# One pipelined block for the end of graph attention, and a routing projection woven into the first feed-forward steps

## What was changed

Skip projection, division, gelu, sum with Z and statistics become one block without barriers. X comes back in five pieces inside it; Z is written straight by ScalarE and transposed from there, so VectorE no longer copies it; the bias of the skip term becomes a product with a row of ones on TensorE; the sum with Z moves from GpSimd to VectorE, and of the sums with X every second one does. The loops are unrolled. The routing projection loses its own stage: its first two blocks go ahead of the first feed-forward step, the other 24 between the products of the first two steps; ScalarE copies the transposed blocks straight into r_zt_all. The routing weights leave behind step 1 (they left ahead of step 0), and the first product for ties moves from ahead of step 8 to ahead of step 9.

```diff
@@ -2156,13 +2156,6 @@
                         step(i)
                     dve.wait_ge(product, SLOTS)
             q_ph.close()
-            with ExitStack() as ph:
-                block = ph.enter_context(nc.Block())
-
-                @block.sync
-                def _(sp):
-                    sp.dma_start(X[:, :, :], rows(x2_d)).then_inc(x_in, 16)
-                    sp.wait_ge(x_in, 80)
             recycle()
...
-            project("skip", Z, KC, [(aw_skip, D)], lambda dve, b, po, chain, at: nc.vector.tensor_tensor(
-                skip[:, bass.ds(b, 1), :], po[:, 0:D].unsqueeze(1), ab_skip[:, :].unsqueeze(1), ALU.add), 0,
-                norm_of=X, meanwhile=route_loads)
...
+                zt = ph.enter_context(nc.sbuf_tensor("f_zt", [P, 2, KC, P], F32))
+                pt = [ph.enter_context(nc.psum_tensor(f"f_pt{k}", [P, KC, P], F32)) for k in range(2)]
+                po = [ph.enter_context(nc.psum_tensor(f"f_po{k}", [P, 512], F32)) for k in range(2)]
+                EDGES = [0, 2, 7, 12, 18, BLOCKS]
+                x_back = [sem(f"f_x_back{c}") for c in range(len(EDGES) - 1)]
...
+                @block.sync
+                def _(sp):
+                    for c in range(len(EDGES) - 1):
+                        sp.dma_start(X[:, EDGES[c]:EDGES[c + 1], :], rows(x2_d, EDGES[c + 1])[:, EDGES[c]:EDGES[c + 1], :])\
+                            .then_inc(x_back[c], 16)
+                    load_broadcast(sp, gamma[:, :], a["L1_gnn_gamma"], route_in)
+                    load_broadcast(sp, beta[:, :], a["L1_gnn_beta"], route_in)
...
+                @block.tensor
+                def _(pe):
+                    def turn(b):
+                        if b >= BLOCKS:
+                            return
+                        pe.wait_ge(z_set, b + 1)
+                        wait_count(pe, zt_set, b - 1)
+                        for c in range(KC):
+                            last = nc.tensor.transpose(pt[b % 2][:, c, :], Z[:, b, c * P:(c + 1) * P], ident[:, :])
+                        last.then_inc(z_turned, 1)
+
+                    turn(0)
+                    turn(1)
+                    for b in range(BLOCKS):
+                        pe.wait_ge(zt_set, b + 1)
+                        wait_count(pe, out_set, b - 1)
+                        nc.tensor.matmul(po[b % 2][:, 0:D], ones[0:1, :], ab_skip[0:1, :], start=True, stop=False)
+                        for c in range(KC):
+                            last = nc.tensor.matmul(po[b % 2][:, 0:D], zt[:, b % 2, c, :], aw_skip[:, c, :], start=False,
+                                                    stop=(c == KC - 1))
+                        last.then_inc(product, 1)
+                        turn(b + 2)
+
+                @block.scalar
+                def _(act):
+                    def normed(b):
+                        act.wait_ge(x_back[chunk_of(b)], 16)
+                        nc.scalar.activation(Z[:, b:b + 1, :], X[:, b:b + 1, :], ACT.Identity, scale=scale[:, b:b + 1],
+                                             bias=shift[:, b:b + 1]).then_inc(z_set, 1)
+
+                    def copy_turned(b):
+                        act.wait_ge(z_turned, b + 1)
+                        wait_count(act, product, b - 1)
+                        nc.scalar.activation(zt[:, b % 2, :, :], pt[b % 2][:, :, :], ACT.Copy).then_inc(zt_set, 1)
+
+                    def gelu(b):
+                        act.wait_ge(out_set, b + 1)
+                        nc.scalar.activation(skip[:, b:b + 1, :], skip[:, b:b + 1, :], ACT.Gelu).then_inc(gelu_set, 1)
+                    normed(0)
+                    normed(1)
+                    for b in range(BLOCKS):
+                        copy_turned(b)
+                        if b + 2 < BLOCKS:
+                            normed(b + 2)
+                        if b >= 2:
+                            gelu(b - 2)
+                    gelu(BLOCKS - 2)
+                    gelu(BLOCKS - 1)
+                    act.wait_ge(var_set, 1)
+                    nc.scalar.activation(stat[:, :], stat[:, :], ACT.Sqrt).then_inc(root_set, 1)
+                    act.wait_ge(ends_ready, 1)
+                    for b in range(BLOCKS):
+                        nc.scalar.activation(skip[:, b:b + 1, :], skip[:, b:b + 1, :], ACT.Identity, scale=scale[:, b:b + 1],
+                                             bias=shift[:, b:b + 1]).then_inc(applied, 1)
+                    act.wait_ge(var_x, 1)
+                    nc.scalar.activation(stat[:, :], stat[:, :], ACT.Sqrt).then_inc(root_x, 1)
...
 
                     def divide(b):
-                        values = by_block[:, one(b), :].rearrange("p o (n d) -> p (o n) d", d=HD + 1)[:, :, 0:HD]
-                        nc.vector.tensor_tensor(values, values, den[:, one(b), :].rearrange("p o n -> p (o n)")
+                        nc.vector.tensor_tensor(values(b), values(b), den[:, b:b + 1, :].rearrange("p o n -> p (o n)")
                                                 .unsqueeze(2).broadcast_to([P, HEADS, HD]), ALU.mult).then_inc(divided, 1)
 
                     def add_skip(b):
                         dve.wait_ge(divided, b + 1)
-                        nc.vector.tensor_tensor(
-                            skip[:, one(b), :].rearrange("p o (n d) -> p (o n) d", d=HD),
-                            skip[:, one(b), :].rearrange("p o (n d) -> p (o n) d", d=HD),
-                            by_block[:, one(b), :].rearrange("p o (n d) -> p (o n) d", d=HD + 1)[:, :, 0:HD], ALU.add)\
-                            .then_inc(out_set, 1)
+                        dve.wait_ge(product, b + 1)
+                        nc.vector.tensor_tensor(skip[:, b:b + 1, :].rearrange("p o (n d) -> p (o n) d", d=HD), values(b),
+                                                po[b % 2][:, 0:D].rearrange("p (n d) -> p n d", d=HD), ALU.add).then_inc(out_set, 1)
+
+                    def add_z(b):
+                        dve.wait_ge(gelu_set, b + 1)
+                        nc.vector.tensor_tensor(skip[:, b:b + 1, :], skip[:, b:b + 1, :], Z[:, b:b + 1, :], ALU.add)\
+                            .then_inc(y_set, 1)
...
 
+                    def add_x(b):
+                        dve.wait_ge(scaled, b + 1)
+                        dve.wait_ge(shifted, b + 1)
+                        nc.vector.tensor_tensor(X[:, b:b + 1, :], X[:, b:b + 1, :], skip[:, b:b + 1, :], ALU.add)\
+                            .then_inc(x_dve, 1)
...
-                    passes(divide, add_skip, look)
+                    divide(0)
+                    divide(1)
+                    for b in range(BLOCKS + 5):
+                        if b < BLOCKS:
+                            add_skip(b)
+                        if b + 2 < BLOCKS:
+                            divide(b + 2)
+                        if 0 <= b - 4 < BLOCKS:
+                            add_z(b - 4)
+                        if 0 <= b - 5 < BLOCKS:
+                            look(b - 5)
                     dve.wait_ge(seen, BLOCKS)
                     norm_ends(dve, Chain(dve, n_chain), var_set, root_set)
-                    nc.vector.sem_inc(may_add, 1)
-                    for b in range(2 * LAG):
-                        times_gamma(b)
...
+                        if b < BLOCKS:
+                            times_gamma(b)
+                        if 0 <= b - 1 < BLOCKS and (b - 1) % 2:
+                            add_x(b - 1)
+                        if 0 <= b - 3:
+                            look_x(b - 3)
                     dve.wait_ge(seen_x, BLOCKS)
                     norm_ends(dve, Chain(dve, n_chain_x), var_x, root_x)
...
                 def _(pool):
-                    with pool.Fori(0, BLOCKS) as b:
-                        pool.wait_ge(gelu_set, b + 1)
-                        nc.gpsimd.tensor_tensor(skip[:, one(b), :], skip[:, one(b), :], Z[:, one(b), :], ALU.add)\
-                            .then_inc(y_set, 1)
-
-                        nc.gpsimd.tensor_tensor(X[:, one(b), :], X[:, one(b), :], beta[:, :].unsqueeze(1), ALU.add)\
+                    pool.wait_ge(route_in, 16 * 8)
+                    for b in range(BLOCKS):
+                        pool.wait_ge(z_set, b + 1)
+                        nc.gpsimd.tensor_tensor(X[:, b:b + 1, :], X[:, b:b + 1, :], beta[:, :].unsqueeze(1), ALU.add)\
                             .then_inc(shifted, 1)
-                    with pool.Fori(0, BLOCKS) as b:
+                    for b in range(0, BLOCKS, 2):
                         pool.wait_ge(shifted, b + 1)
                         pool.wait_ge(scaled, b + 1)
-                        nc.gpsimd.tensor_tensor(X[:, one(b), :], X[:, one(b), :], skip[:, one(b), :], ALU.add)\
-                            .then_inc(x_set, 1)
+                        nc.gpsimd.tensor_tensor(X[:, b:b + 1, :], X[:, b:b + 1, :], skip[:, b:b + 1, :], ALU.add)\
+                            .then_inc(x_pool, 1)
...
             every = sb("r_every", [P, NODES])
```

(170 more changed lines are left out.)

## The computation

```python
def _layernorm(x, axis=-1, eps=1e-05):
    ...
# x: (3125, 256) nodes, src and dst: (50000,) edges, dst sorted
x = x + _L0_gnn_ref(_layernorm(x, axis=-1), ...)               # two graph convolutions
x = x + _L0_ffn_ref(_layernorm(x, axis=-1)[None], ...)[0]      # top 2 of 8 experts
x = x + _L1_gnn_ref(_layernorm(x, axis=-1), ...)               # attention over edges, below
x = x + _L1_ffn_ref(_layernorm(x, axis=-1)[None], ...)[0]      # routed feed-forward, below

def _gnn_layer(x, edge_index, ...):
    ...
    agg = jax.ops.segment_sum(attn[:, :, None] * v[src], dst, num_segments=n)
    out = agg.reshape(n, HID) + (x @ Wskip + bskip)
    h = jax.nn.gelu(out, approximate=False)
    y = x + h
    mu = jnp.mean(y, axis=-1, keepdims=True)
    var = jnp.var(y, axis=-1, keepdims=True)
    return (y - mu) / jnp.sqrt(var + 1e-05) * gamma + beta

def _L1_ffn_ref(x, attention_mask, wr, br, w1, b1, w2, b2):
    weights = (jnp.einsum('bsd,do->bso', x, wr) + br)[..., 0]
    k = max(1, int(CAPACITY * s))
    kk = k - 1 if k > 1 else 1
    _, idx = jax.lax.top_k(weights, k)
    sel_idx = idx[:, :kk]
    sel = jnp.take_along_axis(x, sel_idx[:, :, None], axis=1)
    h = jax.nn.gelu(jnp.einsum('bkd,dh->bkh', sel, w1) + b1)
    y = jnp.einsum('bkh,hd->bkd', h, w2) + b2
    w_sel = jnp.take_along_axis(weights, sel_idx, axis=1)
    y = y * w_sel[..., None]
    ...
    return processed + x
```

## The kernel as it stood

| what | before |
|---|---|
| median time | 2150.02 us (3 runs, 2140.16 to 2152.15) |
| profiled execution, its own time | 2154.22 us |
| its span | 2152.6 us |
| TensorE busy | 1624.9 us, 75% |
| VectorE busy | 1288.1 us, 60% |
| ScalarE busy | 829.3 us, 39% |
| GpSimd busy | 686.2 us, 32% |
| granted TensorE clock, 1835 to 1845 / 1876 to 1920 / 1920 to 1968 / 2000 to 2100 | 1.00 / 0.50 / 0.50 / 1.00 |
| TensorE busy, 1835 to 1845 / 1920 to 1968 | 10.00 of 10 us / 30.62 of 48 us |

### Profiler output for the unedited kernel

How to read it: one execution, slowest core, us unless ns; L and a number is a source line. 1 busy time by engine, 2 the same in 40 slices (tenths; PEclk the granted TensorE clock), 3 DMA queues, 4 the chain that set the end, 5 groups by cost and what they waited for, 6 DMA issues and landing times. The chain is left out here.

```text
span 2152.6 us, 37644 instructions
## 1 busy us (share of the span) xinstructions
PE 1624.9 (75%) x9101; PEld 1185.4 (55%) x9102; DVE 1288.1 (60%) x3123; ACT 829.3 (39%) x2081; POOL 686.2 (32%) x786
## 2 busy tenths in 40 slices
PE   4499999699860599980495878887888885509998
PEld 3366777466450366650383555555555553409887
DVE  8697665322450122225486787888777883784953
ACT  4455554300042122210121565555555554536333
POOL 7200000030006211117106766666666650383000
PEclk9699999899955799995697898999888997756999
DMA  4345231265702121213327776666666652100001
GB/s 147 36 170 187 108 123 53 94 223 188 275 0 92 63 65 64 65 46 100 119 89 208 231 208 193 197 195 200 197 195 195 194 161 67 43 0 33 0 0 60
DMA packets 117350, 262.93 MB, mean 122 GB/s; under 512 B 23998, under 2 KB 67251, under 8 KB 116795
## 3 DMA queue, kind: packets, MB, share of 16 engines
q0 software_dynamic: 41856, 133.37, 21.6%
q1 hardware_dynamic: 66703, 119.38, 16.3%
q10 hardware_dynamic: 8652, 8.43, 1.3%
HBM read 198.02 MB, written 63.49 MB: 121 GB/s over the span
## 5 line engine op out<-in xcount | busy, mean ns | idle before, releaser
L1866 PE MATMUL a_pm<-a_msg,a_oh 128*128 128x264 f32 x832 | 298.0, 473 | 0.2
L1947 ACT ACTIVATE a_total<-a_pm x416 | 161.2, 388 | 265.0 <-PE a_pm L1866 227.8
L1809 POOL DMA_INDIRECT early<-kv_d,src_i x198 | 192.9, 974 | 208.9 <-POOLq L1733 107.9
L1843 PE MATMUL a_pq<-a_Q,a_oht 128*128 x1248 | 210.0, 306 | 32.5 <-DVE a_oht L2030 15.4
L311 PE MATMUL b_pc<-G,X 128*128 128x384 bf16 x925 | 196.4, 326 | 0.0
L1843 PEld LDWEIGHTS a_pq<-a_Q,a_oht 128*128 128x128 bf16 x1248 | 131.3, 106 | 118.0 <-issue 80.3
L582 ACT ACTIVATE X<-b_pb 128x400 bf16<-128x400 f32 x296 | 148.2, 503 | 116.1 <-PE b_pb L922 115.7
L754 DVE TENSOR_TENSOR early<-iota_k,slot_key 128x1600 bf16<-128x1600 bf16 x148 | 146.4, 989 | 54.8 <-PE b_pb L922 54.6
L922 PE MATMUL b_pb<-early,oh_b 128*128 128x200 bf16 x1184 | 155.9, 253 | 15.9 <-DVE early L754 11.1
L1866 PEld LDWEIGHTS a_pm<-a_msg,a_oh 128*128 128x128 f32 x832 | 140.1, 211 | 30.2 <-issue 5.7
L1585 DVE TENSOR_TENSOR m_hid<-m_ph,m_b 128x512 f32<-128x512 f32 x56 | 38.7, 692 | 174.2 <-PE m_ph L1514 174.2
(11 more groups left out here) (403 smaller groups left out, 3280.6 us busy)
## 6 DMA issues: line engine op xcount, KB each, us to landing
cg_d<-X SPq DMA_DIRECT2D x33, 800.0 KB, 3.4
c_ring<-cg_d SPq DMA_DIRECT2D x33, 800.0 KB, 4.4
a_dlrow<-dlr_d SPq DMA_DIRECT2D x26, 512.0 KB, 4.9
m_w<-in_L_ffn_W SPq DMA_DIRECT2D x16, 512.0 KB, 9.5
zs_d<-zero SPq DMA_DIRECT2D x7, 1024.0 KB, 6.5
m_zin<-zs_d SPq DMA_DIRECT2D x56, 128.0 KB, 2.1
y_d<-m_y POOLq DMA_DIRECT2D x56, 128.0 KB, 2.0
kv_d<-a_kv SPq DMA_DIRECT2D x26, 260.0 KB, 2.0
```

The lines of the kernel that those rows point to most:

```text
L1809: pool.indirect_dma_start(kvr[g % KV], None, kv_d[:, :], bass.IndirectOffsetOnAxis(ap=src_i[:, g:g + 1], axis=0))\
L1843: done = nc.tensor.matmul(pq[p % PQ][:, k, :], oht[:, i % 2, 2 * j + k, :], q_rows[:, m * D:][:, bass.ds(where[k], D)], start=(k == 0 and ...
L1866: nc.tensor.matmul(pm[:, bass.ds(banks["at"][k % 8], VW)], oh[:, k, :], msg[:, s % MSGS, :], start=False, stop=False, skip_group_check=Tru ...
L1947: nc.scalar.activation(total[:, bass.ds(banks["to"][k % 8], VW)], pm[:, bass.ds(banks["of"][k % 8], VW)], ACT.Copy).then_inc(taken, 1)
```

## Measured

Slower: a run takes 3.4% more time than it did.

| what | before | after |
|---|---|---|
| median time | 2151.09 us (4 runs, 2140.16 to 2154.15) | 2223.7 us (4 runs, 2219.7 to 2226.05) |
| ratio | | 1.0345, 95% interval 1.031 to 1.038: slower |
| span of the profiled execution | 2152.6 us | 2224.2 us |

The profiled executions reach the end of the attention loop at times that differ by some 15 us from kernel to kernel, so the stages are compared by their lengths from there.

What follows compares the result with a forecast made beforehand. Bounds: barrier-separated stages from 1812 to 1969, then TensorE's gapless feed-forward. Saving 31 us, losing 1 and 20, gives 10 to 11 us faster: 2139 us, range 2112 to 2176.

Steps and rivals of the forecast that it cites:

- 31 us saved by the fused block: Skip term to gelus: work begins near 1818, 48 us plus 5 of filling, gelus end near 1871 instead of 1902.
- 1 lost in the statistics: Gamma and statistics of X: VectorE goes from four operations per pair of blocks to five, 1 us lost.
- 20 lost by the weave: Woven steps, routing weights leaving 43 us later, and TensorE's wait for counts: 20 us lost in all.
- Six passes of 0.216 us: Fused block on TensorE: six passes at 0.216 us each and the transposes, about 1.5 us per block.
- 1.85 was taken for a block: Fused block: 1.85 us per block, 48 us in all, before 5 us of filling.
- 76 us to the end of step 1: Woven steps: 76 us to the end of step 1, against 63 before.
- The waits: Woven steps: TensorE waits in order, about 2.8 us instead of 0.87 sixteen times, about 1 us for eight others.
- The wait for the counts ahead of step 9: Routing weights leave 43 us later, so the counts make TensorE wait some 7 us ahead of step 9.
- The other side: Woven steps: waits keep the clock at half, 30 us more, about 2170 us; chance of slower 0.25.
- That GpSimd slows some of VectorE's work: Fused block: VectorE's four operations per block take about 0.42 us, some slowed by GpSimd; no size given.

Runs made afterwards that it cites:

- the fused block alone: Changed kernel with the skip bias product on 128 rows and the routing projection back in its own stage; 2121.51 us, ratio 0.985 to the kernel before.

## Looking back

### Why the prediction was wrong

**The main cause.** The change made the kernel slower, 2223.7 us against 2151.1 (ratio 1.0345, 1.031 to 1.038), because it put TensorE at half clock in the two stretches that it rewrote: 0.50 from 1815 to 1910 in the fused block and from 1947 to 2050 in the woven steps. Where only the one-row bias product was put on all 128 rows, in the same passes and columns, the clock rose to 1.00 and the time fell to 2175.0 us. Where only the waits in the woven steps were filled with repeated products on all rows, it rose there too and the time fell to 2186.0 us. With both, the whole change took 2142.5 us, which is 81 us less, where the loss was 73. By an estimate some 15 of the 81 us are not the clock's: at the same half clock a fused block took 3.58 us with the one-row bias and 2.99 with the wide one. That leaves some 66 us, most of the loss, to the clock.

**The forecast and the step that failed.** The forecast was 2139 us, within 2112 to 2176: 31 us saved by the fused block, 1 lost in the statistics, 20 lost by the weave. What failed is the price of TensorE's passes. "Six passes of 0.216 us", with the transposes about 1.5 us a block, took the pass from the feed-forward steps, where the clock is 1.00, and put it into stretches with other work without a reason why the clock would be 1.00 there too. At half clock a pass took 0.43 us (1.72 for four), and the one-row bias added its 0.59 us. The kernel before had both cases to look at. TensorE pauses for 5 us or more behind the attention loop, and after it the clock stood at 0.50 in every kernel here. The kernel before left that level within 4 us of its first transpose in the skip projection (1.00 from 1831 on), while in its routing stage, of thin products and transposes, it stood at 0.50 for 31 us with TensorE busy 30.62 of them. On TensorE the fused block was like the first of these stages but for the one-row bias, and took 3.58 us a block; the woven steps mixed feed-forward products with the work of the second.

**The fused block: mechanism right, price of the passes wrong.** X in pieces did start the work 10 us sooner. With the bias on 128 rows the gelus ended 54.9 us behind the attention loop, against 90.6 before: 36 us saved where 31 were forecast, at 1.70 us from gelu to gelu where 1.85 was taken for a block. With the one-row bias it was 99.8, so that the 31 us gained became 9 lost.

**The weave: the sum was near at full clock, with fills in it.** It was forecast to take 76 us to the end of step 1, and took 112.3. With the clock up it took 78.0 to the copy of the routing weights, which follows at once, and the weave lost 21 us (2142.5 us with it, 2121.5 without; 25 by the stretch from the start of the routing work to the end) where 20 were forecast. That it comes so near is in part luck, since the time of the fills is in these numbers. The waits were forecast rightly in kind: in the chain of the change a product, its gelu, a copy, the thin product, VectorE's sum and the next turn follow one another in 4.56 us, 3.41 of them TensorE's at half clock. Half of these and the other 1.15 would make some 2.9 us at full clock, an estimate, where 2.8 were forecast and 3.07 were measured with the fills. The wait for the counts ahead of step 9 was forecast at 7 us and measured at 7.8, and 2.7 more went with it, since the step behind the wait began at half clock (9.64 us in place of 6.91). The extra work in the statistics of X cost 1.1 us (26.9 against 25.8), as forecast.

**The other side was named, but for one stretch only.** Half clock in the woven steps was named, at 30 us (filling them gave back 38, and 32.5 with the wide bias), yet as a price of waits. Waits alone do not explain it: with the same pauses filled by one-row products TensorE was busy 130 of 130 us, and the clock stayed at 0.50. For the fused block the risk was not named at all, and there the forecast was off by more: 31 us gained became 9 lost. With this swing of 40 us, 2139 + 40 + 30 would have made 2209.

The Trainium skill (TensorE: Matmul & The Clock Gate, Part 1, What's actually happening) says that a monitor sets the clock by how busy TensorE has been. If busy is read as the busy time of a profile, the traces do not agree: 92.91 of 95 us and 130 of 130 us busy, at 0.50.

**What stays open.** Which part of the woven steps holds the clock down, the pauses beside the full products or the thin products and transposes, was not separated; only fills on all rows against fills on one row were. The routing stage before, which has no feed-forward products, shows 0.50 with hardly a pause (30.62 of 31 us busy). The weave at full clock without the added work was not run, so the 21 to 25 us hold some time of the fills. That a one-row product costs 0.59 us a block beside the clock is read from single blocks at half clock in three kernels with the wide bias, 2.99 us in each; no run tested it by itself.

### What to carry to other kernels

Price a TensorE pass at the clock of the stretch that it will run in: look what the engine did in the stretches where the clock rose and in those where it did not, and when a pass uses one row or one column, price the whole stretch at both levels. A one-row product is a cheap way to add a bias only in the count of passes; here the identity times a bias spread over the partitions costs the same passes, and took 42 to 49 us less in three pairs of kernels. And work woven between dependent steps waits with each of them, 1.15 us of 4.56 here: the weave lost 21 to 25 us even with the clock up and its waits filled, and the fused block alone was the better kernel, 2121.5 us.

### What the runs showed of the hardware that was not expected

A TensorE that is busy by the profile can sit at half clock throughout: 130 of 130 us at 0.50 with fills on one row, where the same fills on 128 rows had 67 of 67 us at 1.00. More work was faster: the fills on 128 rows added products and took 38 us off.

The rows of a product change the clock, and products that alternate between one row and 128 take longer at the same clock. The recorded length of the bias is the same, 1.22 us on one row, and 1.22 us on 128 rows in the first block of the kernel with the wide bias, before its clock rose; but the block took 3.58 us against 2.99. The weight loads show one place where the time goes: on 128 rows the load for the bias began 0.22 us ahead of its product (1813.35 against 1813.57), and with one row both began together (1857.63). That this makes up all of the difference is not shown.

```profile
1857.63 0.50 PEld L2228 LDWEIGHTS f_po<-ab_skip,ones 1*128 1x128 f32 x2 [0.33 <-issue]
1813.35 0.55 PEld L2228 LDWEIGHTS f_po<-ab_skip,ident 128*128 128x128 f32 x2
```

The Trainium skill (TensorE: Matmul & The Clock Gate, Why this matters for your kernels) says of small contractions that a product on 32 rows takes as long as one on 128; for one row the recorded lengths agree, the time of the block does not.

That GpSimd slows some of VectorE's work was forecast, without a size. With the wide bias and the clock up it set the pace of the fused block for a while. While GpSimd's additions ran without a pause (10.00 us busy from 1830 to 1840) a block took 2.43 us, and 1.52 before they began. Two of VectorE's four operations were the slow ones, the sum with Z and the division, at 0.95 and 0.97 us in place of 0.42; the statistics and the sum with the skip term in PSUM kept 0.41 and 0.40. The groups from 1831 to 1841:

```profile
L2288 DVE TENSOR_TENSOR a_skip<-a_skip,early 128x256 f32<-128x256 f32 x5 | 4.7, 948 | 0.0
L2277 DVE TENSOR_TENSOR a_total<-a_total,f_den 128x256 f32<-128x256 f32 x4 | 3.9, 972 | 0.0
L210 DVE BATCH_NORM_STATS2 halves<-a_skip 128x6 f32<-128x256 f32 x5 | 2.1, 414 | 0.0
L2283 DVE TENSOR_TENSOR a_skip<-a_total,f_po 128x256 f32<-128x256 f32 x4 | 1.6, 397 | 0.0
```
